# Second attention: value tiles of the preparation kept in the memory of later tiles, bias matmuls moved forward, two blocks made one

**Profile.** The page is one execution under the profiler, slowest core; times in us unless marked ns, Lnnn a source line. Parts: engine busy times, 40 slices in busy tenths (PEclk is TensorE's granted clock), DMA queues, the critical chain, the costliest instruction groups (busy, mean ns, idle before and its releaser), DMA issues. The chain is left out here.

```text
span 1587.4 us, 26288 instructions
## 1 busy us (share of the span) xinstructions
PE 1470.8 (93%) x8162; PEld 1173.6 (74%) x8162; DVE 1320.1 (83%) x2170; ACT 1026.6 (65%) x1764; POOL 552.1 (35%) x508
## 2 busy tenths in 40 slices
PE   5699999969999669999999999999999999689897
PEld 4366566537878548888888888888888888568686
DVE  7878777548888749999999999999999999778696
ACT  5256556635555358878778887778887787455353
POOL 4211212121454234453355433454433540023342
PEclk9899999989999779999999999999999999899899
DMA  3500010021540395334443444443444531205600
GB/s 129 180 21 21 21 31 11 1 100 22 121 72 1 113 280 119 82 80 105 106 106 88 86 102 94 106 102 85 90 106 92 116 82 40 85 18 96 106 11 27
DMA packets 88770, 129.22 MB, mean 81 GB/s; under 512 B 9089, under 2 KB 63489, under 8 KB 88705
## 3 DMA queue, kind: packets, MB, share of 16 engines
q1 hardware_dynamic: 88224, 126.82, 33.9%
q0 software_dynamic: 480, 1.57, 0.5%
HBM read 46.40 MB, written 15.86 MB: 39 GB/s over the span
## 5 line engine op out<-in xcount | busy, mean ns | idle before, releaser
L318 ACT ACTIVATE ab_PTh<-PS 128x512 fp32r<-128x512 f32 x512 | 278.9, 598 | 149.5 <-PE PS L272 147.9
L324 DVE TENSOR_TENSOR ab_PTl<-PS,ab_PTh 128x512 fp32r<-128x512 f32 x512 | 329.1, 684 | 43.0 <-ACT ab_PTh L318 38.5
L298 DVE TENSOR_REDUCE ab_nmax<-PS 128x1 f32<-128x1024 f32 x256 | 310.7, 1214 | 8.8 <-PE PS L260 8.8
L304 ACT ACTIVATE ab_probs<-PS,ab_nmax 128x1024 f32<-128x1024 f32 x256 | 288.3, 1126 | 0.0
L272 PE MATMUL PS<-ident,ab_probs 128*128 128x128 f32 x2048 | 266.3, 273 | 0.4 <-DVE ab_PTl L324 0.3
L272 PEld LDWEIGHTS PS<-ident,ab_probs 128*128 128x128 f32 x2048 | 237.7, 141 | 27.6 <-issue 1.4
L258 PE MATMUL PS<-ab_K,ab_QS 128*128 128x512 f32 x512 | 223.6, 437 | 8.8 <-PEq L1327 6.5
L777 DVE TENSOR_REDUCE pa_NMP<-PS 128x4 f32<-128x512 f32 x288 | 179.2, 684 | 56.9 <-PE PS L657 56.1
L260 PE MATMUL PS<-ab_K,ab_QS 128*128 128x512 f32 x512 | 202.1, 395 | 0.0
L289 PE MATMUL PS<-ab_PTl,ab_V 128*128 128x512 f32 x512 | 201.4, 393 | 0.0
L748 ACT ACTIVATE ca_PT<-PS 128x1024 f32<-128x1024 f32 (+1 forms) x192 | 149.1, 810 | 80.7 <-PE PS L688 78.6
(11 more groups left out here) (213 smaller groups left out, 2603.8 us busy)
## 6 DMA issues: line engine op xcount, KB each, us to landing
e_cw<-cw SPq DMA_DIRECT2D x16, 1024.0 KB, 26.3
ab_K<-ab_rh SPq DMA_DIRECT2D x62, 256.0 KB, 4.3
ab_K<-ab_T SPq DMA_DIRECT2D x62, 256.0 KB, 5.1
ab_T<-ab_raw SPq DMA_DIRECT2D x120, 128.0 KB, 2.3
ab_VS<-v_b SPq DMA_DIRECT2D x16, 512.0 KB, 5.6
ab_QS<-ab_rh SPq DMA_DIRECT2D x31, 256.0 KB, 2.9
ab_QS<-ab_T SPq DMA_DIRECT2D x31, 256.0 KB, 3.7
e_W<-in_f_w SPq DMA_DIRECT2D x20, 384.0 KB, 6.3
```

The lines of the kernel that those rows point to most:

```text
L298: nc.vector.tensor_reduce(nmax[:, k % 4:k % 4 + 1], src, AX.X, ALU.max, negate=True).then_inc(A.max_ready, 1)
L304: nc.scalar.activation(prob[k % 2][:, 0:w], flat(bank(k))[:, 0:w], ACT.Exp, bias=nmax[:, k % 4:k % 4 + 1], scale=1.0, **kw).then_inc(A.p_r ...
L318: nc.scalar.activation(part(k, PTh, a, b), src(m, a, b), ACT.Copy).then_inc(A.ph_ready, 1)
L324: nc.vector.tensor_tensor(part(k, PTl, a, b), src(m, a, b), part(k, PTh, a, b), ALU.subtract).then_inc(A.pl_ready, 1)
```

**Timings so far.**

| | before |
|---|---|
| time, median of 3 runs | 1585.75 us (1584.57 to 1586.02) |
| the profiled execution's own time | 1589.16 us |
| its span in the trace | 1587.4 us |
| TensorE busy | 1470.8 us (93%) |
| VectorE busy | 1320.1 us (83%) |
| ScalarE busy | 1026.6 us (65%) |
| GpSimd busy | 552.1 us (35%) |

**Computes.**

```python
# attention b, on layernorm(x): 16 heads of 64
q = input_embeds @ Wq.T + bq
k = input_embeds @ Wk.T + bk
v = input_embeds @ Wv.T + bv
q, k, v = (split_heads(q), split_heads(k), split_heads(v))
q, k = _apply_rope(q, k)
scores = jnp.einsum('bhqd,bhkd->bhqk', q, k) * scale
attn = jax.nn.softmax(scores, axis=-1)
out = jnp.einsum('bhqk,bhkd->bhqd', attn, v)
out = out.transpose(0, 2, 1, 3).reshape(B, S, NUM_HEADS * HEAD_SIZE)
return out @ Wo.T + bo
```

**Patch.** The preparation's block is removed; each engine's part of it becomes the beginning of that engine's part in the block of the pairs. The value tiles get 14 different places instead of six: the probabilities, raw, OT, the sine table and, by tensors that are allocated and released ahead of PTh and PTl (A.early, 16 tensors of 4 KB in each partition in the same memory), parts of PTh[1], PTl[0] and PTl[1]; only OT is used twice. VectorE evicts tiles 13 and 15. SyncE stores tiles 0 to 7, waits for the first queries and keys and for those stores, loads the first pair's values, stores tiles 8 to 12, loads the other head's queries and keys, and stores the last three tiles. The bias matmuls come after the first half of tile 8 and no longer after the last one, and GpSimd's copy of Wo to Wo32 after the value split. The waits for the stores stand where each place is first written again in the first pair. Bodies that moved without a change are left out of the diff.

```diff
@@ -226,6 +226,9 @@
     V = A.V = [sb(f"V{j}", [P, QT, vm], f32r) for j in range(2)]
     probs = A.probs = sb("probs", [P, 2, S], f32)
     prob = A.prob = [probs[:, j, :] for j in range(2)]
+
+    with ExitStack() as early:
+        A.early = [early.enter_context(nc.sbuf_tensor(f"{tag}_early{i}", [P, S], f32)) for i in range(16)]
     PTh = [sb(f"PTh{i}", [P, QT, C], f32r) for i in range(2)]
     PTl = [sb(f"PTl{i}", [P, QT, C], f32r) for i in range(2)]
     nmax = sb("nmax", [P, 4], f32)
@@ -1167,9 +1170,16 @@
         Wrot = Wo32[:, HB - 3, :].bitcast(bf16)
         sin_first = flat(Wo32[:, 0:S // E, :])
         tabs = [tab[:, 0, :], tab[:, 1, :], sin_first, tab[:, 2, :]]
-        vp = [A.prob[0], A.prob[1], A.OT[0][:, :], A.OT[1][:, :], T1[0][:, :], T1[1][:, :]]
-        buf = [0, 1, 2, 3] * 3 + [4, 5, 2, 3]
-        uses = lambda i, t: sum(x == i for x in buf[:t])
+
+
+
+        early = [t[:, :] for t in A.early]
+        places = [(A.prob[0], 0), (A.prob[1], 0), (raw[0][:, :], 1), (raw[1][:, :], 1), (A.OT[0][:, :], 2), (A.OT[1][:, :], 2),
+                  (early[8], 3), (early[9], 3),
+                  (early[12], 4), (early[13], 4), (early[14], 4), (early[15], 4),
+                  (early[4], 4), (sin_first, 2), (A.OT[0][:, :], 2), (A.OT[1][:, :], 2)]
+        PROB, RAW, OUT, LOW0, PART1 = range(5)
+        by_vector = (13, 15)
...
-        with ExitStack() as cv:
-            sem = lambda n: cv.enter_context(nc.semaphore(f"vb_{n}"))
-            NB = 3
-            mm, out, k_done = sem("mm"), sem("out"), sem("k_done")
-            block = cv.enter_context(nc.Block())
-
-            def store(eng, t):
...
-                                           start=h == 0, stop=h == HB - 1)
-                ins.then_inc(ob_ready, 1)
-
-            @block.scalar
-            def _(act):
-                for t in range(NT):
-                    act.wait_ge(mm, t + 1)
-                    if uses(buf[t], t):
-                        act.wait_ge(st[buf[t]], 16 * uses(buf[t], t))
-                    if buf[t] == 4:
-                        for i in range(2):
-                            act.wait_ge(parts_ready[i], 1)
-                    nc.scalar.activation(vp[buf[t]], flat(PS[:, 2 * (t % NB):2 * (t % NB) + 2, :]),
-                                         ACT.Copy).then_inc(out, 1)
...
+        out, out_v = sem("out"), sem("out_v")
+
+        def store(eng, t):
+            b, kt = t // QT, t % QT
+            if t in by_vector:
+                eng.wait_ge(out_v, by_vector.index(t) + 1)
+            else:
+                eng.wait_ge(out, sum(x not in by_vector for x in range(t + 1)))
+            eng.dma_start(v_dram[b, kt].rearrange("p h c -> p (h c)"), places[t][0]).then_inc(st[places[t][1]], 16)
+
...
+        def prepare_gpsimd(pool):
+            pool.wait_ge(r_free, 5)
+            add_parts(pool, 0, 0, 0)
+            load_qk(nc.gpsimd, 0, 0, qk_first)
+            pool.wait_ge(r_free, 9)
+            stage_weights(pool, 1)
+
+        def prepare_tensor(pe):
+            def half(t, h):
+                if h == 0 and t >= NB:
+                    pe.wait_ge(out, t - NB + 1)
+                x = slice(t * P, (t + 1) * P)
+                o, cs = PS[:, 2 * (t % NB) + h, :], slice(h * C, (h + 1) * C)
+                nc.tensor.matmul(o, xl[:, x], W[:, cs], start=True, stop=False)
+                ins = nc.tensor.matmul(o, xh[:, x], W[:, cs], start=False, stop=True)
+                if h == 1:
+                    ins.then_inc(mm, 1)
+
+            project(pe, 0, 0, 6)
+            project(pe, 0, 1, 7)
+            pe.wait_ge(w_ready, 1)
+            for i in range(2 * NT):
+                half(i // 2, i % 2)
+                if i < 6:
+                    project(pe, 0, i + 2, 6 + i % 2)
+                if i == NT:
+                    pe.wait_ge(r_free, 8 + 1)
+                    pe.wait_ge(ld, 96)
+                    for h in range(HB):
+                        ins = nc.tensor.matmul(PS[:, 6, 0:E], bvt[:, h:h + 1].broadcast_to([DB, P]), Wo[0:DB, h, :],
+                                               start=h == 0, stop=h == HB - 1)
+                    ins.then_inc(ob_ready, 1)
+
+        def prepare_scalar(act):
+            for t in range(NT):
+                if t in by_vector:
+                    continue
+                act.wait_ge(mm, t + 1)
+                if t == 14:
+                    act.wait_ge(st[OUT], 32)
+                nc.scalar.activation(places[t][0], flat(PS[:, 2 * (t % NB):2 * (t % NB) + 2, :]),
+                                     ACT.Copy).then_inc(out, 1)
...
+            nc.vector.memset(A.rsum[:, 0, 4:5], 0.0).then_inc(parts_done, 2)
+            dve.wait_ge(ob_ready, 1)
+            nc.vector.tensor_tensor(add, PS[:, 6, 0:E], bob, ALU.add).then_inc(ob_sum, 1)
+            dve.wait_ge(ob_sum, 1)
+            nc.vector.tensor_tensor(X[:, :, :], X[:, :, :], add.unsqueeze(1).broadcast_to([P, NT, E]),
+                                    ALU.add).then_inc(ob_sum, 1)
+            for t in by_vector:
+                dve.wait_ge(mm, t + 1)
+                if t == 15:
+                    dve.wait_ge(st[OUT], 32)
+                nc.vector.tensor_copy(places[t][0], flat(PS[:, 2 * (t % NB):2 * (t % NB) + 2, :])).then_inc(out_v, 1)
 
         block = c.enter_context(nc.Block())
 
@@ -1422,12 +1427,17 @@
 
         @block.sync
         def _(sp):
-            for i in range(4):
+            for t in range(QT):
+                store(sp, t)
+            have_qk(sp, 0, 0)
+            for i in (PROB, RAW, OUT, LOW0):
                 sp.wait_ge(st[i], 32)
             load_v(sp, 0)
+            for t in range(QT, 13):
+                store(sp, t)
             load_qk(sp, 1, 0)
-            for i in range(6):
-                sp.wait_ge(st[i], 16 * uses(i, NT))
+            for t in range(13, NT):
+                store(sp, t)
 
             def body(it, first, last):
                 if last:
@@ -1444,12 +1454,19 @@
                 sp.wait_ge(A.s_ready, it * 16 + 16)
                 hold(sp, held)
                 load_qk(sp, 1, it + 1)
+                if first:
+                    sp.wait_ge(st[OUT], 80)
+                    sp.wait_ge(st[PART1], 80)
             each_pair(sp, body)
 
         @block.gpsimd
         def _(pool):
+            prepare_gpsimd(pool)
             for j in range(2):
                 split_v(pool, j, 0)
+            pool.wait_ge(ob_sum, 2)
+            pool.wait_ge(st[OUT], 80)
+            nc.gpsimd.tensor_copy(Wo32[:, :, :], Wo[:, :, :]).then_inc(wo_ready, 1)
 
...
             sc = lambda it, k: A.scores(it, k, loaded=loaded)
+            prepare_tensor(pe)
+            pe.wait_ge(out_v, len(by_vector))
             sc(0, 0)
             sc(0, 1)
+            pe.wait_ge(out, NT - len(by_vector))
+            pe.wait_ge(ob_sum, 1)
...
-                act.wait_ge(st[i], 48)
+            prepare_scalar(act)
+            act.wait_ge(st[PROB], 32)
             A.exponent(act, 0, 0)
 
             def body(it, first, last):
@@ -1525,12 +1546,15 @@
                     if not last or k < 15:
                         A.exponent(act, it, k + 1)
                     if first and k == 8:
-                        for i in range(2, 4):
-                            act.wait_ge(st[i], 64)
+                        act.wait_ge(st[OUT], 80)
                     if k % 4 == 0 and not (first and k <= 4):
 
                         A.output(act, it, k)
+                    if first and k == 4:
+                        act.wait_ge(st[PART1], 80)
                     A.high_parts(act, it, k)
+                    if first and k == 0:
+                        act.wait_ge(st[RAW], 32)
                     if k < 4 and not last:
...
+            prepare_vector(dve)
             A.maximum(dve, 0, 0)
             A.maximum(dve, 0, 1)
-            for i in range(4, 6):
-                dve.wait_ge(st[i], 16)
-
```

More of the change, by code:

```diff
@@ L1144, in attention_b @@
         bvt = sb("bvt", [DB, HB], bf16)
-        st = [sem(f"v_st{i}") for i in range(6)]
+        st = [sem(f"v_st{i}") for i in range(5)]
         ld, wst_ready, r_full, r_free, parts_done, den_ready, proj_ready, proj_add, wo_ready, held = (
@@ new lines, in attention_b @@
+        out, out_v = sem("out"), sem("out_v")
[6 more added lines that the diff above has]
+            eng.dma_start(v_dram[b, kt].rearrange("p h c -> p (h c)"), places[t][0]).then_inc(st[places[t][1]], 16)
+        NB = 3
+        mm, k_done = sem("mm"), sem("k_done")
+        def prepare_gpsimd(pool):
[4 more added lines that the diff above has]
+            stage_weights(pool, 1)
@@ new lines, in prepare_scalar, with prepare_vector @@
+        def prepare_scalar(act):
[7 more added lines that the diff above has]
+                                     ACT.Copy).then_inc(out, 1)
+        def prepare_vector(dve):
+            nc.vector.memset(A.rsum[:, 0, 0:1], 0.0).then_inc(A.pl_ready, PL0)
+            nc.vector.memset(A.rsum[:, 0, 1:2], 0.0).then_inc(A.o_ready, O0)
```

(18 more changed lines are left out.)

**Outcome.** New time over old: 0.9956, so close to no change.

| | before | after |
|---|---|---|
| time, median of 9 runs each | 1586.09 us (1584.57 to 1590.91) | 1579.24 us (1577.76 to 1583.12) |
| span of the profiled execution | 1587.4 us | 1577.5 us |

The ratio is 0.9956, 95% interval 0.9946 to 0.9967: about 7.0 us less. The time lies inside the range of the prediction, 2.4 us above its likeliest value.

What follows compares the result with a forecast made beforehand. The preparation was taken as bound by memory for the value tiles, not by an engine. First scores 10 us earlier, about 2 lost at the second pair, 1 returned by the clock: net 9 us, 1576.8 us, range 1570 to 1583.

Steps and rivals of the forecast that it cites:

- The barrier: Ahead of the first scores: a barrier follows the store waits; first score matmul at 581.76 after 6.48 us of idle TensorE.
- Evictions near 569, first scores at 572, bound by the loads of the first queries and keys: Second attention's preparation: without store waits evictions finish some 12 us earlier; first scores wait for loads, starting some 10 us earlier.
- Landings worked out from the bytes ahead, at 300 GB/s: DMA queue: eight stores (4.2 MB) and loads (1.6 MB) land first keys at 571 to 572; 12 MB clear near 592.
- GpSimd's first product for the second pair's queries and keys near 596, about 2 us lost at the handover from the first pair to the second: Handover to second pair: product 4.5 us earlier, not 10; 5.5 us of lag against 3.5 of slack, about 2 us lost.
- The clock gives back 1 us: TensorE idles less, so a somewhat earlier rise of its clock may return 1 us.

**Why the prediction was right in its direction and mechanism, and 2 us too hopeful.**

The main cause of the gain: the value tiles of the preparation no longer wait for stores to free their places. With the six old places in one block (and the evictions, the bias matmuls and the order of the stores as they had been) ScalarE waited 6.54 us for a store again, the first scores came 34.8 us after the preparation's start instead of 26.8, and the time was that of the kernel before (ratio 0.9995, 0.9985 to 1.0005). With the new places and two blocks they came at 26.6 us and the time was 1579.09 us against 1583.78 for the kernel before on the same chip. With the new places, one block and all sixteen stores issued first, as they had been, they came at 29.8 us and the time was 1579.73 us against 1583.78.

- **The barrier.** The prediction told the 6.48 us of idle TensorE ahead of the first scores together with the waits for stores and did not say which was the price. The block's end costs little: put back alone, it left the first scores within 0.2 us, though the profile names it as what ended 5.38 us of idle time. It was the last gate behind a wait for the first keys; TensorE then began 0.73 us after their landing instead of 0.13, so some 0.6 us is its own price, and loads that happened to land 0.8 us earlier in that execution hid it. With the old places, one block instead of two brought the first scores forward by 1.1 us, and of that 0.2 us reached the second pair.
- **Evictions near 569, first scores at 572, bound by the loads of the first queries and keys.** Right: the last eviction ran from 567.41 to 568.64, TensorE then waited 4.61 us for the keys' load, and began at 571.98. Counted from the preparation's start the gain is 9.15 us and not 10; 0.63 us of the difference in absolute time is that the execution came to this stage earlier.
- **Landings worked out from the bytes ahead, at 300 GB/s.** This held for the changed kernel: the first keys landed at 571.85, where 571 to 572 was forecast, and the last store ahead of the exchange at 593.92, where the queue was to be clear near 592. It is no law. With all sixteen stores issued first, 4.2 MB more, the first scores came 3.0 us later and not the 14 us of the bytes. SyncE's queue accepted seven stores only over 11.80 us, and the loads on GpSimd's queue passed in between: 11.6 us to landing, 9.1 with eight stores ahead. The Trainium skill, "DMA: Bandwidth & Descriptors", section "Queues, rings and completion order", says that each DMA engine goes round the queues it has work for, a packet at a time. The trace with all sixteen stores first agrees in that the two queues take turns: the last load on GpSimd's queue landed at 573.94, ahead of stores that SyncE's queue had issued from 561.92 on, the first of which landed at 574.05. How fine the turns are, no run here shows.
- **GpSimd's first product for the second pair's queries and keys near 596, about 2 us lost at the handover from the first pair to the second.** Right: 595.91, 4.0 us earlier from the start, for first scores 9.15 us earlier; that is 5.2 us of lag against 3.2 of slack, where 5.5 against 3.5 was forecast. The prediction left out that GpSimd's copy of Wo now stands ahead of this product and waits for the last stores; it ended at 595.95, when the exchange of halves, the DMAs that this product needs, had just landed (595.63), so that it cost next to nothing is luck. The second pair's first scores cannot come sooner than 24.3 us after that product, so of the 3.2 us of slack nothing was left, TensorE waited 1.50 us for keys, and the spacing from the last scores to the next pair's first grew from 3.61 to 5.34 us, a loss of 1.7. That this wait is the loss was shown from both sides: with the exchange moved ahead of the last three stores (and GpSimd's copy of Wo behind its products) it fell to 0.42 us, the spacing to 4.26 us, and the time to 8.7 us under the kernel before (6.0 to 11.4, so the timing alone does not tell it from 7.0); with two stores moved behind the first loads it rose to 6.32 us, and the time was only 2.4 us under.
- **The clock gives back 1 us.** This step failed. From the first scores to the reciprocal in step 11 of the first pair it took 40.11 us before and 40.36 after. TensorE stood idle ahead of the first scores in both (6.48 and 4.61 us), and in both it started with matmuls of about 0.77 us, which became 0.4 to 0.5 us within some 10 us; the granted clock in the 10 us from the first scores on was 0.67 of 2.4 GHz before and 0.54 after, near the lower level of 1.2. Only the kernel with two stores fewer ahead of the first loads, which came to its first scores after 2.21 us of idle time, began them at 0.47 us each.

The sum was 10 less 2 plus 1, 9 us. Measured were 9.15 less about 2 and nothing from the clock: 7.1 us in the traces, 7.0 by the ratio.

What stays open: the order of the stores is worth 1.4 us in the traces (all sixteen ahead of the first loads against eight), and the timed intervals overlap. The forward move of the bias matmuls and VectorE's share of the evictions were not tried alone. In the changed kernel both end before 569, and TensorE then waits 4.61 us for the keys; the bias matmuls take 1.06 us there and two more evictions by ScalarE would take some 2 us, so by this estimate neither is worth anything once the places are new. For the experiments with the new places, the ratios give gains that are 1.1 to 2.2 us smaller than those of the single traces (4.6 instead of 6.8 with two blocks; with the old places in one block it is 0.8 instead of 0.2), and the trace of the kernel before that they are compared with was not taken beside them; why they differ was not found. Differences of 1 to 2 us between the experiments are therefore known from one trace each.

**What to carry to other kernels.**

When a staging buffer is waited for, give it memory that belongs to something needed only later, and put the wait for the store where that thing is first written. Then look at what the DMA queue still has to carry ahead of the next stage: an earlier start is worth nothing beyond the slack of the next loads, and a store that nobody waits for belongs behind the small transfers that somebody does (here 1.1 us at the handover, in the trace). An idle stretch that the profile puts down to a block's end may belong to what the block waited for: here the profile gave it 5.38 us, and some 0.6 us were its own.

**What the runs showed of the hardware.**

- **Waiting for a landing before the next issue empties the DMA engines.** With one more such wait in SyncE's queue (two stores at 570.83, the next load at 574.84) their busy share from 20 to 45 us after the preparation's start was 0.85 instead of 0.91, and GpSimd's first product behind it came 2.0 us later, with the same bytes to move.
- **A block's end can wait for GpSimd's loads.** With the preparation in a block of its own, GpSimd's drain at the block's end lasted 8.56 us, until 571.18, 0.3 us after the last load on its queue had landed, though nothing in that block waits for these loads.
- **The landing time of a load on one queue follows what the other queue holds, by less than its bytes.** The last two 256 KB loads on GpSimd's queue landed in 6.7 us with six value stores (3.1 MB) issued ahead, 9.1 with eight, and 11.6 where the other eight followed without a pause, the ninth at 561.00, ahead of the last load at 561.45, and the rest meanwhile. The eight more stores (4.2 MB, some 14 us at 300 GB/s) cost 2.5 us. The Trainium skill, "DMA: Bandwidth & Descriptors", section "Issuing engines are not separate DMA queues", says that DMAs of different issuing engines run on the same 16 DMA engines and interleave; the numbers agree.
- **A stall of TensorE can cost more than its length.** After 6.32 us of waiting at the second pair's start it restarted with matmuls of 0.76 us, the granted clock of the next 10 us was 0.80 instead of 1.00, and the stretch to the reciprocal took 1.8 us more than after a wait of 1.50 us.
